# A Mamba-2 layer with a ternary feed-forward: column halves for the product inside a chunk, softplus operands in PSUM, the state's decay on GpSimd

### Which function is being tuned?

```python
proj = hidden_states @ in_proj_w.T          # gate | x, B, C | dt
hBC = silu(conv1d(hBC, conv_w) + conv_b)    # four taps, causal
dt = softplus(dt + dt_bias)
A_dt, x_dt = -exp(A_log) * dt, x * dt
A_cumsum = cumsum(A_dt)                     # inside each chunk of 128
M = (C @ B.T) * exp(segment_sum(A_dt))      # 128 x 128, per head and chunk
Y_diag = M @ x_dt                           # the product inside a chunk
states = (B * exp(A_last - A_cumsum)).T @ x_dt
state[c+1] = state[c] * exp(A_last) + states[c]
Y_off = (C @ state[c]) * exp(A_cumsum)      # the product between chunks
y = rmsnorm(Y_diag + Y_off + D * x) * norm_w * silu(gate)
out = y @ out_proj_w.T
```

### What does the change do?

Four edits.

1. The product inside a chunk is made for each head in two halves of the output's partitions (`COL_TILES`): 64 columns of weights and output partitions 0 to 63, then 64 to 127. 16 products of half the weights stand where 8 stood.
2. The decay of the state moves from VectorE to GpSimd, where it stands at the end of the slot, with the same two waits.
3. In the softplus, t (exp of -|v|) and u (t - 0.5) move from SBUF to PSUM banks 4, 5 and 2, 3. Two operations on the tables read `p_acs` and `p_dt` in PSUM where they read copies.
4. The tables of head step 0 are loaded straight from `tab_stage` and `e_stage`, ahead of the two stores to DRAM; the wait for the stores stands at the end.

```diff
+COL_TILES = (slice(0, 64), slice(64, 128))
...
+        p_half = psum[:, 2:4, :].rearrange("p b n -> p (b n)").rearrange("p (c l) -> p c l", c=NCH)
+        p_exp = psum[:, 4:6, :].rearrange("p b n -> p (b n)").rearrange("p (c l) -> p c l", c=NCH)
...
+            sp.dma_start(dskip[0][:, :], d_skip[bass.ds(0, HH)].partition_broadcast(128)).then_inc(sem["tab_in0"], 16)
             sp.wait_ge(sem["dtdec"], 1)
+            sp.dma_start(tabs[0][:, 0:4, :, :].rearrange("p k c h -> p (k c h)"),
+                         tab_stage[:, 0, :, :, :].rearrange("p k c h -> p (k c h)")).then_inc(sem["tab_in0"], 16)
+            sp.wait_ge(sem["e_last"], 1)
+            sp.dma_start(tabs[0][:, 4, :, :].rearrange("p c h -> p (c h)"),
+                         e_stage[:, 0, :, :].rearrange("p c h -> p (c h)")).then_inc(sem["tab_in0"], 16)
+            load_abc(1, 1, 0)
             sp.dma_start(tabs_d.rearrange("s p n -> p s n"),
...
-            sp.wait_ge(sem["e_last"], 1)
...
-            load_abc(1, 1, 0)
-            sp.wait_ge(sem["tabs_out"], 32)
-            load_tabs(0, 0)
             sp.wait_ge(sem["gate_l"], KT)
             sp.dma_start(raw[:, :], w_out[0, :, :]).then_inc(sem["raw_in"], 16)
+            sp.wait_ge(sem["tabs_out"], 32)
...
+                        if 0 < c < NCH - 1:
+                            k = 7 * hs + c
+                            pool.wait_ge(sem["yoff"], k)
+                            pool.wait_ge(sem["s_new"], k)
+                            pool.tensor_tensor(heads(state[:, :]), heads(state[:, :]), per_head(tb[:, 4, c, :]),
+                                               ALU.mult).then_inc(sem["s_dec"], 1)
...
-                act.activation(half_of(a_dt, i), half_of(a_dt, i), ACT.Exp, scale=-1.0).then_inc(sem["dt_exp"], 1)
+                act.activation(half_of(p_exp, i), half_of(a_dt, i), ACT.Exp, scale=-1.0).then_inc(sem["dt_exp"], 1)
...
-                t, u, r, v = (half_of(ap, i) for ap in (a_dt, u_half, series, soft))
+                t, u, r, v = (half_of(ap, i) for ap in (p_exp, p_half, series, soft))
...
-            dve.tensor_tensor(acs_t, last_bc, acs_t, ALU.subtract).then_inc(sem["decay_in"], 1)
+            dve.tensor_tensor(acs_t, last_bc, p_acs, ALU.subtract).then_inc(sem["decay_in"], 1)
...
-                              dts.rearrange(by_step, s=HSTEPS), ALU.mult).then_inc(sem["dtdec"], 1)
+                              p_dt.rearrange(by_step, s=HSTEPS), ALU.mult).then_inc(sem["dtdec"], 1)
...
-                            else:
-                                dve.wait_ge(sem["yoff"], k)
-                                dve.wait_ge(sem["s_new"], k)
-                                dve.tensor_tensor(heads(state[:, :]), heads(state[:, :]),
-                                                  per_head(tabs[half][:, 4, c, :]), ALU.mult
-                                                  ).then_inc(sem["s_dec"], 1)
...
-                            mm = pe.matmul(p_ydiag[:, hc], abc[c % 2][:, h, :], xdt[:, hc], start=True, stop=True)
+                            for rows in COL_TILES:
+                                mm = pe.matmul(p_ydiag[rows, hc], abc[c % 2][:, h, rows], xdt[:, hc], start=True, stop=True)
```

More of the change, by code:

```diff
@@ L804, in _ @@
             dve.tensor_scalar(cw[:, :, :], cw[:, :, :], 0.5, None, ALU.mult).then_inc(sem["cw_half"], 1)
-            u_half, series = abc[0][:, :, :], abc[1][:, :, :]
+            series = abc[1][:, :, :]
             def softplus_step(k, i):
-                t, u, r, v = (half_of(ap, i) for ap in (a_dt, u_half, series, soft))
+                t, u, r, v = (half_of(ap, i) for ap in (p_exp, p_half, series, soft))
                 if k == 0:
```

### Where does the old version spend its time?

How to read it: one execution, slowest core, us unless ns; L and a number is a source line. 1 busy time by engine, 2 the same in 40 slices (tenths; PEclk the granted TensorE clock), 3 DMA queues, 4 the chain that set the end, 5 groups by cost and what they waited for, 6 DMA issues and landing times. The chain is left out here.

```text
span 1987.3 us, 29759 instructions
## 1 busy us (share of the span) xinstructions
PE 1897.3 (95%) x9512; PEld 1531.8 (77%) x9512; DVE 1531.7 (77%) x1847; ACT 988.6 (50%) x2216; POOL 1147.8 (58%) x851
## 2 busy tenths in 40 slices
PE   6489999999999999999999999999999999888996
PEld 5368888887878778888788878877888888666885
DVE  7878777778787777778777777687778877795777
ACT  5355545555455555545545455554555555432431
POOL 3575756656656665665756656556665665732533
PEclk9799999999999999999999999999999999988998
DMA  3331222221222222222212221222122222201211
GB/s 105 106 98 70 83 65 78 80 78 43 85 75 84 64 80 80 75 73 69 85 64 79 80 78 44 83 75 85 64 75 83 75 68 77 94 22 54 69 43 43
DMA packets 55530, 145.54 MB, mean 73 GB/s; under 512 B 11841, under 2 KB 17089, under 8 KB 51266
## 3 DMA queue, kind: packets, MB, share of 16 engines
q1 hardware_dynamic: 55362, 143.46, 21.7%
HBM read 138.19 MB, written 5.25 MB: 72 GB/s over the span
## 5 line engine op out<-in xcount | busy, mean ns | idle before, releaser
L698 DVE SCALAR_TENSOR_TENSOR xch<-psum,cw,xch 128x1023 f32<-128x1023 f32 x180 | 229.7, 1276 | 222.4 <-ACT xch L522 222.3
L544 ACT ACTIVATE abc<-abc,tabs 128x128 f32<-128x128 f32 x1024 | 312.8, 388 | 53.3 <-POOL abc L422 52.3
L1101 PEld LDWEIGHTS psum<-xdt,abc 128*128 128x128 f32 x2048 | 250.7, 193 | 67.9 <-issue 51.4
L472 POOL TENSOR_TENSOR xdec<-xtok,tabs 128x512 f32<-128x512 f32 x112 | 153.3, 1369 | 246.4 <-ACT xtok L549 232.1
L476 POOL TENSOR_TENSOR xdt<-xtok,tabs 128x512 f32<-128x512 f32 x128 | 202.8, 1584 | 159.1 <-ACT xtok L549 159.1
L957 PE MATMUL psum<-xt_h,unit_wh 128*128 128x512 f32 x656 | 259.1, 395 | 20.4 <-DVE bc L698 12.4
L957 PE MATMUL psum<-xt_l,unit_wh 128*128 128x512 f32 x656 | 257.1, 392 | 0.0
L957 PE MATMUL psum<-xt_h,unit_wl 128*128 128x512 f32 x656 | 256.8, 391 | 0.0
L1101 PE MATMUL psum<-xdt,abc 128*128 128x64 f32 x2048 | 245.8, 274 | 10.6 <-DVE abc L882 10.6
L882 DVE TENSOR_TENSOR abc<-abc,gb 128x1024 f32<-128x1024 f32 x128 | 183.7, 1435 | 41.6 <-ACT gb L552 20.1
L957 PE MATMUL psum<-out_wh,zt_h 128*128 128x512 f32 x512 | 214.0, 418 | 0.0
(11 more groups left out here) (172 smaller groups left out, 4192.7 us busy)
## 6 DMA issues: line engine op xcount, KB each, us to landing
abc<-acs_scratch SPq DMA_DIRECT2D x128, 512.0 KB, 3.7
unit_raw<-w_unit SPq DMA_DIRECT2D x79, 256.0 KB, 2.7
raw<-w_out SPq DMA_DIRECT2D x16, 1026.0 KB, 6.4
raw<-w_gate SPq DMA_DIRECT2D x16, 1024.0 KB, 4.8
f_raw<-w_unit SPq DMA_DIRECT2D x20, 256.0 KB, 2.6
down_raw<-w_down SPq DMA_DIRECT2D x11, 256.0 KB, 2.8
acc<-x SPq DMA_DIRECT2D x2, 1024.0 KB, 6.7
tables_scratch<-xch SPq DMA_DIRECT2D x1, 2048.0 KB, 7.7
```

The costliest lines, as they stand in the source:

```text
L472: pool.tensor_tensor(heads(xdec[:, :]), heads(xtok[:, :]), per_head(tb[:, 2, c, :]), ALU.mult).then_inc(sem["xdec"], 1)
L544: last = act.activation(abc[c % 2][:, h, :], abc[c % 2][:, h, :], ACT.Exp, bias=tabs[half][:, 0, c, h:h + 1])
L698: dve.scalar_tensor_tensor(dst[:, j:TOK], prod[:, 0:TOK - j], w[:, 3 - j:4 - j], dst[:, j:TOK], ALU.mult, ALU.add).then_inc(sem["tap"], 1)
L1101: mm = pe.matmul(p_ydiag[:, hc], abc[c % 2][:, h, :], xdt[:, hc], start=True, stop=True)
```

### How fast was the old version?

| | us |
|---|---|
| median of 3 runs (lowest, highest) | 1991.11 (1990.74, 1992.73) |
| the profiled execution's own time | 1989.4 |
| its span | 1987.3 |
| TensorE busy, share of the span | 95% |
| VectorE busy | 77% |
| GpSimd busy | 58% |
| ScalarE busy | 50% |

### What was expected?

TensorE, busy 95% of the span, was taken to bound the scan, and VectorE's chain the prelude. 61 us from the scan plus 15 ahead of it, 76 off 1989.4, gave 1913.4, as median 1915; range 1888 to 2020.

### Faster or slower?

New time over old: 0.972, so faster.

The change takes 1934.18 us (median of 4 runs, 1933.76 to 1939.17) against 1990.92 for the kernel before on the same chip: ratio 0.972, 95% interval 0.9702 to 0.9737. Forecast were 1915 and a range of 1888 to 2020. Two more sets of runs gave 0.9728 and 0.974. The profiled execution is the slowest of the four, 1939.17 with a span of 1937.4, so the two traces account for 50 us, the medians for 57.

What follows compares the result with a forecast made beforehand.

Steps and rivals of the forecast that it cites:

- the full price of the changes: Product inside a chunk: array runs dry going to halves and back, 0.57 us a slot, leaving 0.31 gain; total 1938.
- What bounds the product: Product inside a chunk: weight loads set 0.108 us a pair; halves loading and multiplying in parallel need 0.85 us for 1.73.
- the price of the changes: Product inside a chunk: going from whole array to halves and back, taken as 0.28 us a slot.
- G: Gain per slot from splitting the product inside a chunk, 1.73 to 1.13 us: 0.60 us.
- The rival of loads in a line: Product inside a chunk: half loads go one after another, group stays 1.71 to 1.73 us, total 1976; chance 0.12.
- Slots that count in full: 80 scan slots with convolution products ahead of z's transposes: the whole 0.60 us each is saved, 48 us.
- Slots held by xtok: 48 scan slots (c = 2, 5, 7), z's transposes needing the copy of x by tokens: 0.28 us each, 13 us.
- The free time, 0.28: Slot c = 5: time between xtok's end and z's transposes, less 0.19 for their load, which a shorter product can save.
- The decay: State decay, 96 operations moved from VectorE to GpSimd: addition up to 2.9 us later, effect on the span 0 us.
- The work ahead of TensorE stays covered: Scan, after the decay's move: later VectorE and GpSimd work still reaches TensorE in time, costing 0 us.
- Ahead of the scan: Prelude: softplus saves 11.8 us, table operations 2.2, direct table loads 1; sum 15, between 8 and 18.
- TensorE's wait of 12.85 for the scan has room for it: Prelude: the 11.8 us saved in VectorE's softplus fits inside TensorE's wait for the running sums.

### Why was the prediction right and where it missed?

The direction, the main mechanism and the range were right; the time was 19 us too low, and one step of the working failed outright, that for the prelude. The same sum with the full price of the changes ended at 1938, nearer to 1934 than the 1915 of the forecast. That is chance: the price measured is 0.26 us a slot and not 0.57, and most of what was missing was missing elsewhere.

- **What bounds the product** was right. Loads of 128 columns set 0.108 a pair, and the halves load and multiply side by side. The 16 x 0.053 = 0.85 measured 0.94 (twice), the price of the changes, taken as 0.28 between 0 and 0.57, 0.26. G was 0.53 for 0.60. The rival of loads in a line is excluded by the same runs; its time appears only where all upper halves go first: 1.83.
- The Trainium skill (TensorEngine Tiling (Array Packing), Key Properties) states that a change of tiling mode drains the engine. The trace agrees that a change costs: 0.09 us ahead of the group, 0.05 behind and the rest inside, 0.26 in all, about half of what a full emptying of the array came to by the rows. The page's other sentence, that different tiles can load and multiply in parallel, agrees with 0.94 us for what takes 1.73 on the whole array.
- **Slots that count in full**: 80 x 0.60 = 48 was forecast. The table gives 37 (4.65 us per pair of head steps, 8 pairs). 0.07 of G is 6 us of the gap. Even 0 gave only 0.21 where 0.53 was due: its wait for the copy of B and C and its unnamed idle time grew, by 0.2 and 0.1. c = 4 gave 0.44; nothing waits there, and the rest is spread over the long products in steps of 0.01 to 0.05.
- **Slots held by xtok**: 48 x 0.28 = 13 was forecast, 7 came. The bound by xtok is shown by the 0.04 us between its end and the transposes, and by the gate product put ahead of it, which makes odd 2 and 5 shorter by 0.48. The free time, 0.28, I read from one slot, and it was of an even head step, where the transposes of B and one product more stand behind the group; there 0.38 came. Odd head steps had 0.3 us less and gave 0.03 to 0.06. One slot of each parity would have told that. The slot odd 7 became 0.32 longer, 2.6 us in all, which goes with the decay's move and which nothing in the prediction covered.
- **The decay**: 0 was forecast and 0 measured, but in part by luck. The cover that the prediction counted on held: VectorE waits 2.4 us on the mean in 32 slots (2.9 at most was forecast for one), and TensorE sees 0.9 us of it once. But "The work ahead of TensorE stays covered" failed in odd 7, which became 0.3 longer, and the total is 0 only because even 0 became shorter by as much.
- **Ahead of the scan**: 15 us forecast, 6.9 came on VectorE's chain, and 5.4 in the first pair of profiles, 1.3 having gone to the later start. This is the step that failed, at "TensorE's wait of 12.85 for the scan has room for it". The softplus saved 12.3 us (11.8 forecast) and each of the table operations 1.07 (2.2 forecast for the two). But I moved the running sums earlier without asking what they would then stand beside. They have two inputs in SBUF, as the slow softplus steps had, and met GpSimd's adds, which the softplus had met till then: 12.38 for 4.51, 7.9 us back. With one input in PSUM they take 2.60. The step between softplus and sums (L847, L834 before) now stands beside GpSimd as well, 1.83 for 1.09. The 1 us from the tables came, nearly: ScalarE's exponentials wait 0.88 us for loads of step 0 before and not at all in the change.

In sum: 61 forecast for the scan, 44 came; 15 forecast ahead of it, 6.9 came.

### What carries over to other kernels?

Where loads of weights set the pace of small products, two halves of the output's partitions can nearly halve their time (1.73 to 0.94 us here); order the halves in turns, and count the two changes a group against it (0.26 here). When an operation gets earlier, look at what the other engine does at the new time, above all if both inputs lie in SBUF and GpSimd is at work: the contention moves on to the next such operation, and here it took 7.9 of 12.3 us. Free time read from one turn of a loop holds for that turn; read one of each kind. And when two profiles are compared at one instant, look first whether they stand level at an earlier one: here 1.3 us of difference were there before the first changed instruction ran.

### What did the runs show that was not expected?

- Running sums, eight of 128x128, both inputs in SBUF: 0.39 us each alone, 1.26 to 2.55 each beside GpSimd, all of these ending 0.28 us behind the end of a GpSimd instruction. With one input in PSUM: 0.39 to 0.42 each beside GpSimd.
- Four quarters are as fast as two halves (1.03 and 1.08 us), with twice the instructions, and the program was not slower for them (1934.42 us).
- Going from the whole array to halves and back costs 0.26 us; going between transposes and products costs nothing that shows.
- Load and product overlap on the same rows of the array: 0.108 us a pair before, where a load of 0.107 and a product of 0.053 in a line would take 0.16. One sentence of the Trainium skill (TensorE: Matmul & The Clock Gate, The mechanism) has a load overlap products in flight only when the row group differs, and the measurement decides against it. Another sentence of that section also lets a load go ahead that is meant for the background weight buffer; the overlap does not speak against that one, and no run here shows the buffer.
